# One tile's weighed sums issued amid the score products, and four more idle matmuls near the start

**Profile.** How to read it: one execution, slowest core, us unless ns; L and a number is a source line. 1 busy time by engine, 2 the same in 40 slices (tenths; PEclk the granted TensorE clock), 3 DMA queues, 4 the chain that set the end, 5 groups by cost and what they waited for, 6 DMA issues and landing times.

```text
span 524.4 us, 10083 instructions
## 1 busy us (share of the span) xinstructions
PE 515.1 (98%) x3489; PEld 470.5 (90%) x3489; DVE 403.7 (77%) x839; ACT 281.2 (54%) x467; POOL 173.8 (33%) x162
## 2 busy tenths in 40 slices
PE   8999999999999999999999999999999999999997
PEld 6898988878888999999999896989999898989897
DVE  5889457898987686767775378996969879697985
ACT  4777775245655465555555448272737355363641
POOL 0001021011005777777750432433240606051500
PEclk9999999999999999999999999999999999999999
DMA  8927275111113555886595710711170302121111
GB/s 317 391 102 274 94 291 215 60 32 58 33 61 113 199 180 181 250 284 195 183 144 157 234 41 22 241 54 57 42 239 22 91 24 83 36 65 56 52 50 62
DMA packets 29888, 69.29 MB, mean 132 GB/s; under 512 B 5008, under 2 KB 9488, under 8 KB 28816
## 3 DMA queue, kind: packets, MB, share of 16 engines
q1 hardware_dynamic: 22496, 49.68, 26.2%
q0 software_dynamic: 6912, 18.88, 13.7%
q10 hardware_dynamic: 432, 0.09, 0.1%
HBM read 41.37 MB, written 27.26 MB: 131 GB/s over the span
## 4 chain that ended last, share of the span: by engine, by line
PE 86%; DVE 6%; issue 3%; ACT 2%; DMA 1%; POOL 0%; SPq 0%; DVEq 0%; POOLq 0%; ACTq 0%
PE ps L728 51%; PE ps L929 11%; PE ps L734 8%; PE ps L859 7%; PE ps L961 6%; PE ps L814 1%; DVE probs_f L1560 1%; ACT probs_f L1230 1%; DMA stage_gu<-in_shared 1%; PE ps L823 1%; DVE acc L1336 1%; DMA blk_x<-rows,row 1%; ACT scored_t L1045 1%; PE ps L876 1%; POOL blk_x L695 0%
## 5 line engine op out<-in xcount | busy, mean ns | idle before, releaser
L715 POOL DMA_INDIRECT rows_y<-ytab,slot x64 | 75.5, 1180 | 136.6 <-DVE acc L1575 120.3
L695 POOL DMA_INDIRECT blk_x<-rows,row x80 | 83.8, 1048 | 58.7 <-DVE row L1440 31.5
L728 PE MATMUL ps<-vv,pT 128*128 128x258 f32 x768 | 96.7, 284 | 0.0
L728 PE MATMUL ps<-xT,shared_w 128*128 128x512 f32 x384 | 94.2, 399 | 1.4 <-DVE sil L1317 1.4
L728 PEld LDWEIGHTS ps<-vv,pT 128*128 128x128 f32 x768 | 94.2, 189 | 0.5
L728 PEld LDWEIGHTS ps<-xT,shared_w 128*128 128x128 f32 x384 | 71.9, 191 | 16.8 <-issue 2.2
L728 PE MATMUL ps<-qT,xbT_hi 128*128 128x512 f32 x256 | 79.5, 392 | 1.0 <-ACT scored_t L1045 0.8
L929 PE MATMUL ps<-expert_w,blk_xT 128*128 x480 | 66.6, 288 | 0.2 <-issue 0.2
L929 PEld LDWEIGHTS ps<-expert_w,blk_xT 128*128 128x128 f32 x480 | 59.7, 190 | 0.6 <-issue 0.6
L728 PEld LDWEIGHTS ps<-qT,xbT_hi 128*128 128x128 f32 x256 | 47.2, 188 | 11.9 <-ACT scored_t L1045 2.0
L1230 ACT ACTIVATE probs_f<-probs_f 128x1024 f32<-128x1024 f32 x32 | 33.5, 1048 | 37.7 <-DVE probs_f L1560 37.7
(11 more groups left out here) (164 smaller groups left out, 859.2 us busy)
## 6 DMA issues: line engine op xcount, KB each, us to landing
ytab<-blk_y SPq DMA_DIRECT2D x40, 256.0 KB
keys<-xT SPq DMA_DIRECT2D x8, 1024.0 KB, 5.7
stage_e<-in_experts SPq DMA_DIRECT2D x16, 384.0 KB, 3.2
rows<-xn SPq DMA_DIRECT2D x8, 512.0 KB, 3.0
xbT_hi<-keys SPq DMA_DIRECT2D x8, 512.0 KB, 6.1
xbT_lo<-keys SPq DMA_DIRECT2D x8, 512.0 KB, 7.4
out<-acc SPq DMA_DIRECT2D x32, 128.0 KB, 1.7
acc<-in_x SPq DMA_DIRECT2D x7, 512.0 KB, 8.8
```

The costliest lines, as they stand in the source:

```text
L695: e.indirect_dma_start(out=blk_x[:, q, n, :], out_offset=None, in_=rows, in_offset=bass.IndirectOffsetOnAxis(ap=row[:, 2 * b + n:2 * b + n ...
L715: e.indirect_dma_start(out=rows_y[:, r, k, :], out_offset=None, in_=ytab, in_offset=bass.IndirectOffsetOnAxis(ap=slot[:, k, i:i + 1], axis=0),
L728: ins = e.matmul(dst, stationary(p, k), moving(q, k), start=(n == 0), stop=(n == total - 1))
```

**Timings so far.**

| | before |
|---|---|
| time, median of 3 runs | 526.7 us |
| the profiled execution's own time | 526.41 us |
| its span | 524.4 us |
| mean granted TensorE clock | 0.997 |
| TensorE (PE) busy | 515.1 us, 98% |
| VectorE (DVE) busy | 403.7 us, 77% |
| ScalarE (ACT) busy | 281.2 us, 54% |
| GpSimd (POOL) busy | 173.8 us, 33% |

**Computes.**

```python
x = L0_attn_x                                   # (4, 1024, 256), float32
xn = _layernorm(x, axis=-1)
# attention, 4 batches of 1024 tokens, width 256
q, k, v = xn @ Wq.T + bq, xn @ Wk.T + bk, xn @ Wv.T + bv
z = softmax(q @ k.T / 16) @ v
# feed-forward: 16 experts, the best 2 of each token, and a shared expert of 512
y = sum over the 2 best experts of score * ((silu(xn @ We_gate.T) * (xn @ We_up.T)) @ We_down.T)
y = y + sigmoid(xn @ Wsg.T) * ((silu(xn @ Ws_gate.T) * (xn @ Ws_up.T)) @ Ws_down.T)
return x + z + y
```

**Modification.** In the eight attention groups the `weigh` steps move forward by one place: the first of each group now stands between the second and the third pair of scores, the second stands ahead of `tops`, the third ahead of `spread`, and the fourth behind it. In the last group the tile left over from the group before is the one that stands amid the scores. Group 0 has none. The idle matmuls become 22 ahead of the first turned tokens, where there were 20, and 2 behind them.

```diff
-WARM = 20
+WARM = (22, 2)
...
-        steps += [("scores_max", g, 1), *rows(new), *scores(g, 2), ("scores_max", g, 2), *rows(new + 1)]
+        steps += [("scores_max", g, 1), *rows(new)]
+        if g:
+            steps += weigh(old if g < GROUPS - 1 else old - 1)
+        steps += [*scores(g, 2), ("scores_max", g, 2), *rows(new + 1)]
...
         elif g + 1 < GROUPS:
-            steps += [*ahead[g], *weigh(old), ("tops", g), ("tops_max", g), *behind.get(g, []), *weigh(old + 1), ("spread", g),
-                      ("less", new), ("less", new + 1), ("less", new + 2), ("probs", new), ("probs", new + 1),
-                      ("probs", new + 2), ("probs_lo", new), ("less", new + 3), *weigh(old + 2), ("probs_lo", new + 1),
+            steps += [*ahead[g], *weigh(old + 1), ("tops", g), ("tops_max", g), *behind.get(g, []), *weigh(old + 2),
+                      ("spread", g), ("less", new), ("less", new + 1), ("less", new + 2), ("probs", new),
+                      ("probs", new + 1), ("probs", new + 2), ("probs_lo", new), ("less", new + 3),
+                      *(weigh(old + 3) if g + 2 < GROUPS else []), ("probs_lo", new + 1),
                       *rows(new + 2), ("probs_lo", new + 2), *rows(new + 3)]
             if g + 2 < GROUPS:
-                steps += [*weigh(old + 3), *probs(new + 3)]
+                steps += probs(new + 3)
         else:
-            steps += [("probs", new - 1), *weigh(old - 1), *weigh(old), ("tops", g), ("probs_lo", new - 1), ("tops_max", g),
+            steps += [("probs", new - 1), *weigh(old), ("tops", g), ("probs_lo", new - 1), ("tops_max", g),
...
+            def warm(n):
+                for _ in range(n):
+                    e.matmul(ps[:, 7, :], xT_room[1][:, HI, 0, 0:P], xT_room[1][:, HI, 0, :], start=True, stop=True)
+
             e.wait_ge(warm_made, 1)
-            for _ in range(WARM):
-                e.matmul(ps[:, 7, :], xT_room[1][:, HI, 0, 0:P], xT_room[1][:, HI, 0, :], start=True, stop=True)
+            warm(WARM[0])
...
                         turn(ps[:, b, :], [xn[c % 2][:, n, k * P:(k + 1) * P] for n in range(CT)], turned)
+                    if c == 0:
+                        warm(WARM[1])
```

**After the run.** The kernel needs nearly the same time, 0.29% less.

The kernel after takes 524.99 us (median of 8 runs), the kernel before 526.53 us in the runs beside it: the ratio is 0.9971, with a 95% interval of 0.9960 to 0.9981, so 1.0 to 2.1 us less. The forecast was 524.9 us. The profiled execution took 524.75 us, with a span of 522.8 us where that of before is 524.4.

What follows compares the result with a forecast made beforehand. The prediction took TensorE to bound the kernel, busy 515.1 of 524.4 us. Its sum: 526.7 - 0.8 (attention) + 0.5 (idle matmuls) - 1.7 (clock dip gone) = 524.7, or 524.9 us with a little lost again; range 524.1 to 526.6.

Steps and rivals of the forecast that it cites:

- Attention: Attention groups: moved weighed sums hide waits of 1.2 us, a new last-group wait costs about 0.4; net about 0.8 us less.
- 1.2 us in all: Attention waits a product between score pairs 2 and 3 hides: 0.8 us for ScalarE's score copies, 0.4 for group 1's maximum.
- The last group: Last attention group: only one tile's products, about 2.98 us, cover the maximum, so a wait of about 0.4 us appears.
- The start: Kernel start: two idle matmuls behind the turned tokens cost 0.5 us; the clock dip, somewhat likelier than not, goes, saving 1.7.
- this costs about 1.7 us: Start, 8 to 16 us: granted clock averages 0.79, so 3.4 us at 1.2 GHz, costing TensorE about 1.7 us.
- The strongest way to a slower kernel: Start: idle matmuls cost 0.5 us, the clock stays low 1.7 us more, attention gives only 0.8: 528.1 us; slower, chance 0.06.

**Why the prediction's time held while both of its terms were off.**

**The main cause.** The kernel is faster (526.53 to 524.99 us, ratio 0.9971, interval 0.9960 to 0.9981) because one tile's weighed sums now stand amid the scores of attention group 1, the first group that has sums to do. TensorE used to wait there for ScalarE's copies of scores, since in this group alone ScalarE makes two tiles' probabilities of group 0 between the copies, and for VectorE's running maximum. From a wait that every kernel has in group 1 to the first scores of group 2, the same work took 25.49 us before and 23.56 us after, 1.93 us less. With the new order in group 1 alone it took 23.59 us, and with the new order everywhere but in group 1, 25.51. In that last kernel the stretch from the wait to the end of the span took 206.55 us, where the full change has 204.61 and the kernel before 206.13, and the kernel was slower than before (ratio 1.0020, interval 1.0009 to 1.0031). With the idle matmuls of before and the new order in all groups, the kernel had the full gain (ratio 0.9962, interval 0.9948 to 0.9975; 204.59 us from the wait to the end).

**Attention, forecast 0.8 us less, measured 1.5.** The mechanism was right and its size was off. The term mis-sized is the waits taken away, "1.2 us in all", of which 0.94 in group 1 and 0.26 in the last group: 1.93 us went in group 1 alone. It was read from the waits of the matmul rows, which have 0.55 us at 321.84 and 0.39 us at 334.06 and show nothing at 324.80 and 327.75. The weight loads beside them show gaps of 0.97, 0.36, 0.34 and 0.59 us, 2.26 in all, more than the 1.93 us that went. At the first wait the last weights were loaded by 320.87 us, while the last matmul is counted as busy until 321.29, so 0.42 us of the wait is hidden in it. The Trainium skill says on its page Perfetto Trace Analysis, section Identifying the Most-Contended Engine, that matmul busy time does not tell how close TensorE is to its peak, because matmuls are pipelined, and that the busy share of the weight loads should be used, beside the share of peak arithmetic. In the kernel before, the matmuls are busy for 98% of the span and the weight loads for 90%.

**The last group, forecast 0.4 us of new wait against a 0.26 us wait taken away.** A wait of 0.25 us for the maximum did appear. The other one stayed, at 0.27 us: the sums that now stand amid the scores used to stand behind the spread of the group before, so ScalarE, which starts behind that spread, had no more time than before. The prediction had not counted that. In the weight loads the wait that stayed is 0.48 us, where it was 0.68, the new one is 0.45 us, and one of 0.32 us for the spread of the same group (`less_wide`) is gone, so the last group is about even. From the first scores of group 2 to the end 0.41 us was given back all the same: 0.21 of it up to the first scores of group 6 (115.62 us before, 115.83 after), where no row shows a wait, and 0.20 behind. Where it goes is not shown.

**The start, forecast 1.2 us less, or 1.0 with some lost again; measured none.** The step "this costs about 1.7 us" failed. The dip of the clock from 8 to 16 us was real in the profiled execution of the kernel before, and it was gone in the profile after (granted clock from 8 to 16 us: 1.00, before 0.79); the first 24 gate and up products took 5.69 us where they had taken 7.29. But TensorE did not set the pace there. Its lead of 1.07 us at their end went into two new waits, for ScalarE's turned-back logits (0.30 us) and VectorE's second chunk of tokens (0.23 us), 0.5 and 0.6 us in the rows of the weight loads, and 20.13 us after the first turned tokens the kernel after stood at the same matmul (20.18 us before). With the idle matmuls alone the time did not move (ratio 1.0004, interval 0.9992 to 1.0016; 20.12 us between the same two places), and with four more behind the turned tokens, 0.9 us of added work, the time can't be told from that of the full change (ratio to before 0.9974, interval 0.9961 to 0.9986; 20.11 us). In the kernel before TensorE had no wait at all in that stretch, since the dip used up its slack almost to the last tenth. That is why the chain of work that ended last, on TensorE alone from 8.81 us to past 31 us, looked like a bound.

The step had a second fault: it took the dip of one profiled execution off a median. Of 46 executions of the kernel before, 37 have a mean granted clock of 0.999 or 1.000, seven have 0.996 or 0.997, as the profiled one, and two have 0.994. So a change that removes the dip could have moved the median only a little, whatever a dip costs, and that it costs nothing rests on the traces and on the times by clock: of 27 executions measured together, the four at 0.997 took 526.97 us in the median and the 21 at 0.999 or 1.000 took 527.09. One kernel speaks against it: with the new order in group 1 alone, the four executions at 0.997 took 528.4 us in the median and the four at 1.000 took 527.4, though its trace, at 0.997, has 20.16 us between the same two places. Longer dips go with longer times: the two of the 27 at 0.994 took 528.65 and 528.76 us.

**The sum.** The forecast of 524.9 us was met by luck, by two errors that nearly cancel: about 1.0 us too much at the start, about 0.7 us too little in attention. The strongest way to a slower kernel, a longer dip, did not come about: of 48 executions with 22 idle matmuls ahead, 47 have a mean granted clock of 0.999 or 1.000 and the other one ran at 0.557. With 20 of them there are longer ones: with the new order in group 1 alone, the two executions at 0.994 took 530.39 and 531.34 us, the four at 1.000 between 527.08 and 528.21.

What stays open: whether the two idle matmuls ahead or the two behind keep the clock up was not tried apart. In three traces with 20 ahead and none behind, the clock dipped in two, those with gaps of 1.08 and 1.57 us ahead of the turned tokens, and not in the one with 0.33 us. Where the longer dips lie is not known, as no trace has one, nor why the four executions at 0.997 named above took longer. Why the kernel with the new order everywhere but in group 1 was slower than before by more than its stretch is open too.

**What to carry to other kernels.**

A low clock on the busiest engine is worth something only if that engine has no slack that the dip hides: look for when the other engines' results arrive, and not only for waits, since an engine slowed into step with its suppliers shows none. Ask too whether the other executions have the dip that the profiled one shows. Where matmuls are long, read TensorE's waits from the weight loads, also the short ones; here the matmul rows gave half of what went (0.94 of 1.93 us), the weight loads a little more than all (2.26). Work that can stand anywhere belongs where another engine is just behind, and moving it shortens the cover of the place it leaves: with one tile's sums missing between one group's spread and the next group's third score pair, a wait of 2.72 us appeared that no kernel of the full order has.

**What the runs showed of the hardware.**

The start of the kernel is not the same from one execution to the next. The same 20 idle matmuls took 6.27 us in one trace, 7.56 in another, and the turned tokens, which wait for ScalarE's `xn` in most traces, started between 8.81 and 9.47 us. Between the first turned logits, near 29 us, and a wait on `vv` in attention group 1, near 318 us, the traces differ by up to 1.9 us (288.7 to 290.6 us), with waits on the gathered rows of the experts' blocks of none to 1.2 us, in kernels that have the same steps there. From that wait to the end of the span they repeat to 0.1 us: 204.59, 204.61, 204.63 and 204.67 us in the four traces that have the full new order. For a change worth 1.5 us, the length of a stretch between two fixed places of the work told more than the whole time did.
